# GpSimd's unread product behind each indirect transfer left out, and every stage's place in the order written anew

## The chip, the cores and the metric

The kernel runs on one core of a Trainium2 chip. The metric is the device time of one execution in microseconds (us); three runs of the kernel before gave a median of 625.24 us (623.81 to 627.07). The engines are named as the profile names them: PE is TensorE (its weight loads, PEld, overlap the matmuls), DVE is VectorE, ACT is ScalarE, POOL is GpSimd, SP is SyncE, which here only issues DMAs. A "q" behind a name stands for the engine's own instruction queue.

## What is computed

Eight sequences (batches) of 1024 tokens with 128 features go through one transformer block: a modulated layer norm, linear attention with a five-tap convolution and an output gate, a residual, a second modulated layer norm, and a mixture of eight experts of which each token takes two.

```
h = layernorm(x) * (1 + ca) + sa
q, k, v, gate = h @ Wq.T, h @ Wk.T, h @ Wv.T, h @ Wg.T     # 8 heads of 16, rotary q and k
num = q @ (k.T v) * scale + sum(v);  den = q . sum(k) * scale + S
x = x + ga * (((num / den) + conv5(v)) * gate) @ Wo.T
h = layernorm(x) * (1 + cb) + sb
probs = softmax((h @ Wg + bg) / 5);  two largest, divided by their sum
x = x + gb * sum over the two experts of gate_e * (gelu(h @ W1[e] + b1[e]) @ W2[e] + b2[e])
```

## The kernel before, in words

Each batch passes through some 90 stages with names: `xT`, `qkv`, `kv`, `out` and so on for attention, `choose`, `prefix` and `place` for routing, `scat`, `xg`, `xsT`, `l1`, `l2`, `ost`, `gat`, `comb`, `fin` for the experts. There is no loop nest over stages. A table `AT` gives each stage a tick inside its batch, `BEGIN[b]` (for expert stages `BEGIN_EXPERTS[b]`) is added, and `schedule` hands the stages to each engine in the order of the sums. So every engine has one fixed instruction stream that mixes several batches, an instruction waits with semaphores for what it needs, and whatever stands behind a waiting instruction waits too. Ticks are no times: only their order matters.

The experts work on sorted tokens. For each batch:

- DVE works out the destination row of each of the 2048 (token, choice) pairs (`place`, the last of it L786, with the ready signal at L787).
- POOL scatters the normalised tokens into a DRAM buffer `x_sort`, 16 indirect DMAs of 128 rows (`scat`, L675).
- SP loads groups of four sorted tiles back (`xg`, L318), and one tile of first-layer weights for each of 23 tiles (`w`, L310), into a ring of 16 whose slot frees when ACT has applied the gelu of the tile 16 before.
- PE transposes (`xsT`, L466), multiplies with the first layer (`l1`, L478), ACT applies the gelu (L605), PE multiplies with the second layer (`l2`, L492). ACT drains the result (L613) and stores it to a DRAM buffer `o_sort` (L621).
- When all six stores of the batch have landed, POOL gathers the rows back in token order, 16 indirect DMAs (`gat`, L686). DVE adds the two choices (`comb`, L881 and L884), applies the residual (`fin`, L890 and L893), SP stores the output (L323).

POOL's stream also holds, twice for each batch, the power and the product of a layer norm (`pow1`, `pow2`; L643 and L645), which ACT waits for before it can normalise.

Behind each of the 256 indirect DMAs POOL runs `breathe` (L651): the product of two 128x8 tiles into a tile `rest` that nobody reads. From the second one on, it first waits on `s_rest` for the one before it to be complete.

A semaphore increment is written as `.then_inc(s, 1)` on the instruction whose completion it tells; PE's last matmul of a group carries the one that ACT or DVE waits for.

Of the kernel before, what the change touches and what calls it, by code (L numbers as in the profile page):

```python
# [9 lines left out]
ALU = mybir.AluOpType  # L10
# [3 lines left out]
P = 128  # L14
# [6 lines left out]
J = S // P  # L21
# [14 lines left out]

BEGIN = [0, 208, 387, 592, 792, 1000, 1196, 1396]
BEGIN_EXPERTS = [0, 208, 408, 613, 812, 1013, 1207, 1406]  # L40
AT = {"load": -217, "zero": 143, "stat1_0": -129, "stat1_1": -109, "pow1": -86, "app1_0": -62, "app1_1": -11,
# [19 lines left out]
EXPERTS = ("w", "xg", "xsT", "l1", "l2", "oev", "ost", "gat", "b2", "comb", "fin", "store")  # L61
BY_TICK = sorted((at + (BEGIN_EXPERTS if name.partition("_")[0] in EXPERTS else BEGIN)[b], b, k, name)
                 for k, (name, at) in enumerate(AT.items()) for b in range(B))

def schedule(stage):
    for _, b, _, name in BY_TICK:
        kind, _, n = name.partition("_")
        stage(b, kind, int(n) if n else 0)
# [20 lines left out]
def adaln_moe_kernel(nc, x, wqkvg, wo, wmod, c_t, lepe, w_route, b_route, w1_all, w2_all, b2, rope, consts, out):  # L89
    with ExitStack() as ctx:  # L90
        def sb(name, shape, dt=F32):
            return ctx.enter_context(nc.sbuf_tensor(name, shape, dt))
# [4 lines left out]
        def sem(name):  # L97
            return ctx.enter_context(nc.semaphore(name))
# [22 lines left out]
        tile_ids = consts_f[0:1, 4 * P + E * E + 2 * E:4 * P + E * E + 2 * E + TILES]  # L121
        before, every = sb("before", [P, P], F32R), sb("every", [P, P], F32R)
        zero = sb("zero", [P, GROUP * D])
        minus_half, rest = sb("minus_half", [P, J]), sb("rest", [P, J])
        var_eps = [sb(f"var_eps{i}", [P, J]) for i in range(2)]
        scratch = sb("scratch", [P, 1])
        mod = sb("mod", [P, 6, B])
# [19 lines left out]
        den, rden = sb("den", [P, J * HEADS]), sb("rden", [P, J * HEADS])  # L147
# [7 lines left out]
        logit, key = sb("logit", [P, J, E]), sb("key", [P, J, E])  # L155
# [13 lines left out]
        place = sb("place", [P, J * E])  # L169
# [32 lines left out]
        s_mod_ps, s_mod, s_chain = sem("s_mod_ps"), sem("s_mod"), sem("s_chain")  # L202
        s_gab_dram, s_gab, s_wog = sem("s_gab_dram"), sem("s_gab"), sem("s_wog")
        s_zero = [sem(f"s_zero{i}") for i in range(SORTS)]
        s_tri, s_rest = sem("s_tri"), sem("s_rest")
        s_x = [sem(f"s_in{i}") for i in range(2)]

        s_stats, s_mv, s_veps, s_pw, s_rstd = ([sem(f"{n}{i}") for i in range(2)]
# [48 lines left out]
        def group(b, g):  # L257
            return b * GROUPS + g
# [22 lines left out]
        def owners(engine, b, g):  # L281
            _, found = nc.values_load_multi_w_load_instructions(
                owner[b % LAG][0:1, g * GROUP:min((g + 1) * GROUP, TILES)], [engine], min_val=0, max_val=E - 1,
                skip_runtime_bounds_check_because="an owner is a sum of E - 1 comparisons")
            return found
# [349 lines left out]
        @block.gpsimd  # L635
        def _(pool):
            def deviation(b, n):
                if b == 0 and n == 0:
                    pool.wait_ge(s_set, SETS)
                if b >= 1:  # L640
                    pool.wait_ge((s_xn, s_xn2)[n], CH * b)
                pool.wait_ge(s_veps[n], b + 1)
                pool.tensor_tensor(rstd[n][:, :], var_eps[n][:, :], minus_half[:, :], ALU.pow).then_inc(s_pw[n], 1)  # L643
                pool.wait_ge(s_pw[n], b + 1)
                pool.tensor_tensor(shift[n][:, :], minus_mean[n][:, :], rstd[n][:, :], ALU.mult).then_inc(s_rstd[n], 1)  # L645

            def breathe():

                if rests[0] > 0:
                    pool.wait_ge(s_rest, rests[0])  # L650
                pool.tensor_tensor(rest[:, :], minus_half[:, :], minus_half[:, :], ALU.mult).then_inc(s_rest, 1)  # L651
                rests[0] += 1

            rests = [0]
            def stage(b, kind, n):
                i = b % 2
                if kind == "pow1":
                    deviation(b, 0)
                elif kind == "pow2":
                    deviation(b, 1)  # L660
                elif kind == "vT" and b == 0:
                    pool.wait_ge(s_w["small"], 6 * 16)
                    pool.wait_ge(s_gab, 32)
                    pool.tensor_tensor(wo_g[:, :, :], ga, wo_f[:, :].unsqueeze(1).to_broadcast([P, B, D]),
                                       ALU.mult).then_inc(s_wog, 1)
                elif kind == "scat":
                    if n == 0:
                        pool.wait_ge(s_slot, b + 1)
                        if b < SORTS:
                            pool.wait_ge(s_zero[b], 16 * GROUPS)  # L670
                        else:
                            pool.wait_ge(s_xsT, group(b - SORTS + 1, 0))
                    for k in range(TOP):
                        at = slots[b % LAG][:, k * J + n:k * J + n + 1]
                        pool.indirect_dma_start(x_sort[b % SORTS], bass.IndirectOffsetOnAxis(ap=at, axis=0), xn2[i][:, n, :],  # L675
                                                None).then_inc(s_scat[b % SORTS], 16)
                        breathe()
                elif kind == "gat":
                    if n == 0:
                        for r in range(O_RING):  # L680
                            pool.wait_ge(s_os[r], 16 * len(range(r, group(b + 1, 0), O_RING)))
                        if b >= 1:
                            pool.wait_ge(s_comb, J * b)
                    for k in range(TOP):
                        at = slots[b % LAG][:, k * J + n:k * J + n + 1]
                        pool.indirect_dma_start(og[:, k, n, :], None, o_sort[i],  # L686
                                                bass.IndirectOffsetOnAxis(ap=at, axis=0)).then_inc(s_gat[n], 16)
                        breathe()

            schedule(stage)  # L690

        @block.vector
# [287 lines left out]
```

## Time and profile before

| what | value |
|---|---|
| median of three runs | 625.24 us |
| the profiled execution | 628.03 us, its span 626.2 us |
| busy: PE, DVE, ACT, POOL | 454.2, 343.1, 313.3, 377.2 us |
| indirect DMAs on POOL: scatters, gathers | 128 at 1107 ns, 128 at 1012 ns (mean) |
| the unread products | 256 at 285 ns (mean), 72.9 us |

The span runs from the first to the last instruction of the profiled execution. Busy time is the union of an engine's instructions; a matmul's end is modelled. "<-" names what an instruction waited for; "remote" in a wait, and "another core or an unknown queue" in the chain, are waits whose semaphore changed at a moment at which no instruction of the trace ends. There is only one core here.

### The profile page before, as it was taken

Reading aid. Unit: us, or ns where it says so; the run is one execution under the profiler, and the core shown is the slowest. Engines: PE = TensorE matmul, PEld = TensorE weight load, DVE = VectorE, ACT = ScalarE, POOL = GpSimd, SP = SyncE. Lnnn points to the kernel's source line nnn. Section 1 sums busy time; section 2 is a strip of 40 time slices with the busy share of each in tenths; the row PEclk is TensorE's granted clock in tenths of the full one; section 3 lists DMA queues with packets and bytes.
Section 4 is the critical chain, followed back from the end, with each engine's and each line's share of the span. In section 5 each row is a group of like instructions: output and inputs, shape, how many; then the busy total and the mean of one; then the engine's idle time right before and its main releaser. Section 6 shows DMA issues by size and latency. Waiting matters only on the chain.

```text
span 626.2 us, 10087 instructions
## 1 busy us (share of the span) xinstructions
PE 454.2 (73%) x2808; PEld 378.9 (60%) x2808; DVE 343.1 (55%) x1110; ACT 313.3 (50%) x805; POOL 377.2 (60%) x549
## 2 busy tenths in 40 slices
PE   2777676897999778979987689588956663874710
PEld 1454634875987667769857567487756553764500
DVE  3679795766747656768857756356514403103132
ACT  1554523747867366748665567264534341552300
POOL 1112385285487886786887757745683878066083
PEclk9979696798979988989989899775977886896955
DMA  6503035534665453636365535344344553652121
GB/s 236 218 1 135 11 98 156 170 105 134 181 224 177 124 157 110 199 105 197 101 211 159 157 95 162 97 140 118 117 138 135 170 174 96 215 169 88 69 76 42
DMA packets 59095, 85.57 MB, mean 137 GB/s; under 512 B 10072, under 2 KB 36832, under 8 KB 58784
## 3 DMA queue, kind: packets, MB, share of 16 engines
q1 hardware_dynamic: 43504, 54.95, 28.9%
q0 software_dynamic: 8192, 16.79, 9.0%
q10 hardware_dynamic: 7344, 13.17, 5.6%
q8 instruction: 25, 0.41, 0.3%
q14 instruction: 30, 0.25, 0.1%
HBM read 53.41 MB, written 31.47 MB: 136 GB/s over the span
## 4 chain that ended last, share of the span: by engine, by line
PE 42%; ACT 15%; another core or an unknown queue 14%; DVE 10%; issue 8%; POOL 8%; DMA 2%; ACTq 0%; SPq 0%; DVEq 0%; POOLq 0%
PE ps_hid L478 11%; PE ps_o L492 10%; ACT hid L605 5%; PE bank L371 3%; ACT xn L520 3%; POOL x_sort L675 3%; POOL og L686 2%; PE bank L399 2%; PE bank L415 2%; PE bank L424 2%; ACT conv L557 1%; PE ps_x L466 1%; PE bank L405 1%; PE ps_z L499 1%
## 5 line engine op out<-in xcount | busy, mean ns | idle before, releaser
L675 POOL DMA_INDIRECT x_sort<-xn,slots x128 | 141.8, 1107 | 82.2 <-DVEq L787 62.3
L686 POOL DMA_INDIRECT og<-o_sort,slots x128 | 129.5, 1012 | 80.6 <-DMA o_sort<-o_s 48.3
L605 ACT ACTIVATE hid<-ps_hid,w 128x128 f32<-128x128 f32 x368 | 104.9, 373 | 101.9 <-PE ps_hid L478 45.4
L492 PE MATMUL ps_o<-w_f,hid 128*128 x736 | 112.2, 305 | 58.2 <-ACT hid L605 36.2
L492 PEld LDWEIGHTS ps_o<-w_f,hid 128*128 128x128 f32 x736 | 102.4, 216 | 73.8 <-issue 72.2
L478 PE MATMUL ps_hid<-xs_t,w 128*128 128x128 f32 x736 | 111.8, 303 | 11.7 <-issue 6.7
L478 PEld LDWEIGHTS ps_hid<-xs_t,w 128*128 128x128 f32 x736 | 103.6, 217 | 18.6 <-issue 11.2
L881 DVE SCALAR_TENSOR_TENSOR u<-og,gate,ps_z 128x128 f32<-128x128 f32 x64 | 21.9, 342 | 99.7 <-remote 45.5
L651 POOL TENSOR_TENSOR rest<-minus_half 128x8 f32<-128x8 f32 x256 | 72.9, 285 | 5.8
L643 POOL TENSOR_TENSOR rstd<-var_eps,minus_half 128x8 f32<-128x8 f32 x16 | 27.2, 1700 | 67.0 <-DVE var_eps L708 67.0
L371 PE MATMUL bank<-wqkvg_f,h 128*128 128x384 f32 x128 | 52.1, 528 | 10.0 <-ACT v L545 4.7
L613 ACT ACTIVATE o_s<-ps_o 128x512 f32<-128x512 f32 (+1 forms) x48 | 28.0, 584 | 47.8 <-remote 33.9
L823 DVE TENSOR_TENSOR qk_cos<-bank,rope_f 128x256 f32<-128x256 f32 x64 | 26.7, 418 | 32.3 <-PE bank L371 17.6
L595 ACT ACTIVATE xs_t<-ps_x,mod 128x512 f32<-128x512 f32 (+1 forms) x48 | 37.1, 773 | 14.0 <-remote 6.3
L806 DVE SCALAR_TENSOR_TENSOR conv<-v_t,lepe_f,conv 128x1024 f32<-128x1024 f32 x32 | 40.4, 1263 | 2.0 <-ACT conv L557 1.6
L466 PE MATMUL ps_x<-consts_f,xg 128*128 128x128 f32 x184 | 32.2, 301 | 11.5 <-ACT xs_t L595 7.7
L371 PEld LDWEIGHTS bank<-wqkvg_f,h 128*128 128x128 f32 x128 | 22.5, 202 | 28.4 <-issue 11.3
L499 PE MATMUL ps_z<-b_f,gates_t 64*128 64x512 f32 x32 | 21.0, 741 | 19.4 <-DVE u L884 19.3
L466 PEld LDWEIGHTS ps_x<-consts_f,xg 128*128 128x128 f32 x184 | 24.4, 156 | 16.2 <-issue 11.2
L545 ACT ACTIVATE v<-bank 128x128 f32<-128x128 f32 x64 | 16.9, 280 | 33.4 <-DVE qk_sin L825 27.2
L520 ACT ACTIVATE xn<-xs,shift,rstd 128x128 f32<-128x128 f32 x64 | 26.2, 492 | 8.4 <-POOL shift L645 8.0
L520 ACT ACTIVATE xn<-x,shift,rstd 128x128 f32<-128x128 f32 x64 | 25.8, 495 | 3.1 <-POOL shift L645 3.1
(128 smaller groups left out, 706.4 us busy)
## 6 DMA issues: line engine op xcount, KB each, us to landing
w<-in_w_all SPq DMA_DIRECT2D x184, 129.0 KB
o_sort<-o_s ACTq DMA_DIRECT2D x48, 256.0 KB
xg<-x_sort SPq DMA_DIRECT2D x40, 256.0 KB
x_sort<-zero SPq DMA_DIRECT2D x24, 256.0 KB, 6.2
xs<-in_x SPq DMA_DIRECT2D x8, 512.0 KB
out<-y SPq DMA_DIRECT2D x16, 256.0 KB
x_sort<-xn,slots POOLq DMA_INDIRECT x128
og<-o_sort,slots POOLq DMA_INDIRECT x128
```

The costliest lines, as they stand in the source:

```text
L371: pe.matmul(of(f"qkv_{j}", b)[:, 0:3 * D], h1[i][:, t], wqkvg_f[:, 0:3 * D], start=True, stop=True)\
L466: last = pe.transpose(ps_x[:, t * P:(t + 1) * P], xg[k % XG_RING][:, t, :], ident)
L478: last = pe.matmul(ps_hid[k % 2][:, m % 2, h, :], w1[w % W_RING][:, h * P:(h + 1) * P], xs_t[g % XS_RING][:, t], start=True, stop=True)
L492: last = pe.matmul(ps_o[:, m % GROUP, :], hid[k % HID_RING][:, m % 2, h, :], second.rearrange("p e f -> p (e f)"), start=(h == 0), stop=(h ...
L520: last = act.activation(dst[:, j, :], src[:, j, :], ACT.Identity, bias=shift[n][:, j:j + 1], scale=rstd[n][:, j:j + 1])
L595: act.activation(xs_t[k % XS_RING][:, 0:many * P], ps_x[:, 0:many * P], ACT.Identity, bias=mod[:, 3, b:b + 1], scale=mod[:, 4, b:b + 1]).t ...
L605: last = act.activation(hid[k % HID_RING][:, m % 2, h, :], ps_hid[k % 2][:, m % 2, h, :], ACT.Gelu, bias=w[:, HID + h:HID + h + 1])
L613: act.activation(o_s[k % O_RING][:, 0:many, :], ps_o[:, 0:many, :], ACT.Copy).then_inc(s_oe, 1)
L651: pool.tensor_tensor(rest[:, :], minus_half[:, :], minus_half[:, :], ALU.mult).then_inc(s_rest, 1)
L675: pool.indirect_dma_start(x_sort[b % SORTS], bass.IndirectOffsetOnAxis(ap=at, axis=0), xn2[i][:, n, :], None).then_inc(s_scat[b % SORTS], 16)
L686: pool.indirect_dma_start(og[:, k, n, :], None, o_sort[i], bass.IndirectOffsetOnAxis(ap=at, axis=0)).then_inc(s_gat[n], 16)
L806: dve.scalar_tensor_tensor(conv[:, :], v_t[:, k:k + S], lepe_f[:, k:k + 1], conv[:, :], ALU.mult, ALU.add)\
```

## The change

`breathe`, its semaphore and its tile go, with both calls. The tables `BEGIN`, `BEGIN_EXPERTS` and `AT` get new numbers, so that the order of all engines is another. Work, tile sizes, rings and waits are the same otherwise. The lines below L651 move up by 8 to 10 (L675 becomes L667, L686 becomes L677).

```
-BEGIN = [0, 208, 387, 592, 792, 1000, 1196, 1396]
-BEGIN_EXPERTS = [0, 208, 408, 613, 812, 1013, 1207, 1406]
+BEGIN = [0, 201, 406, 610, 813, 1020, 1232, 1447]
+BEGIN_EXPERTS = [0, 238, 450, 668, 883, 1099, 1310, 1541]
...
-            def breathe():
-
-                if rests[0] > 0:
-                    pool.wait_ge(s_rest, rests[0])
-                pool.tensor_tensor(rest[:, :], minus_half[:, :], minus_half[:, :], ALU.mult).then_inc(s_rest, 1)
-                rests[0] += 1
-
-            rests = [0]
...
                         pool.indirect_dma_start(x_sort[b % SORTS], bass.IndirectOffsetOnAxis(ap=at, axis=0), xn2[i][:, n, :],
                                                 None).then_inc(s_scat[b % SORTS], 16)
-                        breathe()
...
                         pool.indirect_dma_start(og[:, k, n, :], None, o_sort[i],
                                                 bass.IndirectOffsetOnAxis(ap=at, axis=0)).then_inc(s_gat[n], 16)
-                        breathe()
```

POOL, at the end of the first batch's scatters, before: `x_sort0<-xn2_0` is a scatter, `rstd1` the power of the second layer norm of batch 1, `rstd0` that of the first layer norm of batch 2. Fourteen scatters stand ahead of the first row that is a power.

```order
L675 DMA x_sort0<-xn2_0,slots0 3072x128
L651 TENSOR_TENSOR rest<-minus_half 128x8 [waits s_rest]
L643 TENSOR_TENSOR rstd1<-var_eps1,minus_half 128x8 [waits s_veps1,s_xn2]
L645 TENSOR_TENSOR shift1<-minus_mean1,rstd1 128x8 [waits s_pw1]
L675 DMA x_sort0<-xn2_0,slots0 3072x128
L651 TENSOR_TENSOR rest<-minus_half 128x8 [waits s_rest]
```

The same place on POOL now:

```order
L667 DMA x_sort0<-xn2_0,slots0 3072x128 [waits s_zero0,s_slot]
L667 DMA x_sort0<-xn2_0,slots0 3072x128 x11
L643 TENSOR_TENSOR rstd1<-var_eps1,minus_half 128x8 [waits s_veps1,s_xn2]
L645 TENSOR_TENSOR shift1<-minus_mean1,rstd1 128x8 [waits s_pw1]
L667 DMA x_sort0<-xn2_0,slots0 3072x128 x4
```

The power stands behind twelve transfers in place of fourteen, and nothing else stands between the transfers.

POOL near the end, now (`x_sort3<-xn2_1` are the last batch's scatters, `og<-o_sort...` the gathers of the last four batches). Before, two gathers of batch 5 stood between the twelfth and the thirteenth scatter of the last batch, and a product behind every transfer.

```order
L643 TENSOR_TENSOR rstd1<-var_eps1,minus_half 128x8
L645 TENSOR_TENSOR shift1<-minus_mean1,rstd1 128x8
L667 DMA x_sort2<-xn2_0,slots1 3072x128 x2
L677 DMA og<-o_sort0,slots4 128x128 x16
L667 DMA x_sort3<-xn2_1,slots2 3072x128 x16
L677 DMA og<-o_sort1,slots0 128x128 x16
L677 DMA og<-o_sort0,slots1 128x128 x16
L677 DMA og<-o_sort1,slots2 128x128 x16
```

From the last power on POOL has nothing but transfers, 82 in a row, parted only where one waits for its data.

SP, at the last batch's first load of sorted tokens (`xg0<-x_sort3`), before; `w1_7` and so on are loads of first-layer weights, the ISA row ahead of each sets its address and holds the wait for the gelu that frees the slot.

```order
L323 DMA out<-y0 128x512 [waits s_y]
L310 ISA [waits s_gelu]
L310 DMA w1_7<-in_w1_all 128x258
L310 ISA [waits s_gelu]
L310 DMA w1_8<-in_w1_all 128x258
L282 TENSOR_LOAD owner2
L310 ISA [waits s_gelu]
L310 DMA w1_9<-in_w1_all 128x258
L318 DMA xg0<-x_sort3 128x512 [waits s_xsT,s_scat3]
```

The same place on SP now:

```order
L310 DMA w1_2<-in_w1_all 128x258
L310 ISA [waits s_gelu]
L310 DMA w1_3<-in_w1_all 128x258
L310 ISA [waits s_gelu]
L310 DMA w1_4<-in_w1_all 128x258
L318 DMA xg0<-x_sort3 128x512 [waits s_xsT,s_scat3]
L318 DMA xg1<-x_sort3 128x512 [waits s_xsT]
```

The load moved ahead of five weight loads, `w1_5` to `w1_9`, and the second one stands right behind it.

## Rows read from the trace of the kernel before

**Rows 1.** The page, part 1: busy us, share of the span, instructions of each engine.

```profile
PE 454.2 (73%) x2808; PEld 378.9 (60%) x2808; DVE 343.1 (55%) x1110; ACT 313.3 (50%) x805; POOL 377.2 (60%) x549
```

**Rows 2.** The page, part 4: the chain that ended last, shares by engine.

```profile
PE 42%; ACT 15%; another core or an unknown queue 14%; DVE 10%; issue 8%; POOL 8%; DMA 2%; ACTq 0%; SPq 0%; DVEq 0%; POOLq 0%
```

**Rows 3.** The chain in order of time: start us, us, what.

```profile
134.09 8.95 another core or an unknown queue
...
461.33 11.82 another core or an unknown queue
...
571.56 3.90 another core or an unknown queue
```

**Rows 4.** Timeline around 461 us: start us, us, engine line [idle before <-releaser].

```profile
460.55 1.14 PE L478 MATMUL ps_hid<-xs_t,w 128*128 128x128 f32 x8
...
472.21 0.98 POOL L686 DMA_INDIRECT og<-o_sort,slots  x1 [0.16 <-issue]
...
473.18 1.14 ACT L605 ACTIVATE hid<-ps_hid,w 128x128 f32<-128x128 f32 x4 [11.84 <-remote]
...
474.46 1.86 PE L492 MATMUL ps_o<-w_f,hid 128*128 x7 [9.60 <-ACT hid L605]
```

**Rows 5.** Timeline around 276 us, the same columns.

```profile
269.45 1.92 PE L439 MATMUL bank<-wr_f,h_t 128*128 128x8 f32 x16
...
276.25 1.68 POOL L643 TENSOR_TENSOR rstd<-var_eps,minus_half 128x8 f32<-128x8 f32 x1
277.02 0.23 DVE L724 TENSOR_TENSOR logit<-bank,br_f 128x64 f32<-128x64 f32 x1 [5.10 <-remote]
277.11 1.14 ACT L605 ACTIVATE hid<-ps_hid,w 128x128 f32<-128x128 f32 x4 [5.42 <-remote]
```

**Rows 6.** Busy time by stretch: stretch, its length, PE, PEld, DVE, ACT, POOL, PEclk, DMA, GB/s.

```profile
278.40:284.10 5.70, 5.70 (x27) 5.70 (x27) 5.08 (x21) 2.71 (x8) 5.10 (x8) 0.50 0.57 173
...
441.40:447.30 5.90, 5.90 (x43) 4.82 (x42) 5.23 (x15) 1.64 (x5) 5.31 (x8) 1.00 0.29 80
...
451.30:473.40 22.10, 11.78 (x80) 9.98 (x78) 3.65 (x15) 9.03 (x25) 19.42 (x32) 0.73 0.44 127
...
552.30:574.90 22.60, 12.36 (x80) 10.62 (x78) 5.23 (x12) 5.79 (x17) 19.85 (x32) 0.83 0.47 138
```

**Rows 7.** The page, part 5: POOL's groups: busy us, mean ns | idle before.

```profile
L675 POOL DMA_INDIRECT x_sort<-xn,slots x128 | 141.8, 1107 | 82.2 <-DVEq L787 62.3
L686 POOL DMA_INDIRECT og<-o_sort,slots x128 | 129.5, 1012 | 80.6 <-DMA o_sort<-o_s 48.3
...
L651 POOL TENSOR_TENSOR rest<-minus_half 128x8 f32<-128x8 f32 x256 | 72.9, 285 | 5.8
```

**Rows 8.** Timeline of POOL, the last run of 16 gathers.

```profile
594.16 0.99 POOL L686 DMA_INDIRECT og<-o_sort,slots  x1 [19.30 <-DMA o_sort<-o_s]
...
595.54 0.99 POOL L686 DMA_INDIRECT og<-o_sort,slots  x1 [0.16 <-issue]
...
615.71 0.99 POOL L686 DMA_INDIRECT og<-o_sort,slots  x1 [0.16 <-issue]
```

**Rows 9.** Timeline from 72 to 98 us, the first run of scatters.

```profile
73.97 2.02 POOL L675 DMA_INDIRECT x_sort<-xn,slots  x1 [0.17 <-issue]
...
90.78 0.20 DVE L708 TENSOR_SCALAR var_eps<-mv 128x8 f32<-128x8 f32 x1
...
96.50 2.17 POOL L643 TENSOR_TENSOR rstd<-var_eps,minus_half 128x8 f32<-128x8 f32 x1
```

**Rows 10.** Timeline of PE, the last batch's second transpose group.

```profile
543.14 0.66 PE L466 MATMUL ps_x<-consts_f,xg 128*128 128x128 f32 x4 [1.62 <-DMA xg<-x_sort]
```

**Rows 11.** Groups by line: busy us, mean ns of one | idle before.

```profile
L384 PE MATMUL bank<-v,qk 128*128 128x129 f32 x128 | 18.4, 304 | 0.3 <-DVE place L772 0.3
L392 PE MATMUL bank<-consts_f,qk 128*128 128x128 f32 x64 | 9.2, 284 | 3.3 <-DVE ksum_s L836 1.8 <-ACT conv L557 1.5
```

More of the change, by code:

```diff
@@ L35 @@
 FAR = -3e38
-BEGIN = [0, 208, 387, 592, 792, 1000, 1196, 1396]
-BEGIN_EXPERTS = [0, 208, 408, 613, 812, 1013, 1207, 1406]
-AT = {"load": -217, "zero": 143, "stat1_0": -129, "stat1_1": -109, "pow1": -86, "app1_0": -62, "app1_1": -11,
[19 rows of a table removed]
+BEGIN = [0, 201, 406, 610, 813, 1020, 1232, 1447]
+BEGIN_EXPERTS = [0, 238, 450, 668, 883, 1099, 1310, 1541]
+AT = {"load": -146, "zero": 79, "stat1_0": -132, "stat1_1": -123, "pow1": -76, "app1_0": -14, "app1_1": -11,
[19 rows of a table added]
 EXPERTS = ("w", "xg", "xsT", "l1", "l2", "oev", "ost", "gat", "b2", "comb", "fin", "store")
@@ L123, in adaln_moe_kernel @@
         zero = sb("zero", [P, GROUP * D])
-        minus_half, rest = sb("minus_half", [P, J]), sb("rest", [P, J])
+        minus_half = sb("minus_half", [P, J])
         var_eps = [sb(f"var_eps{i}", [P, J]) for i in range(2)]
@@ L204, in adaln_moe_kernel @@
         s_zero = [sem(f"s_zero{i}") for i in range(SORTS)]
-        s_tri, s_rest = sem("s_tri"), sem("s_rest")
+        s_tri = sem("s_tri")
         s_x = [sem(f"s_in{i}") for i in range(2)]
```

38 rows, old and new, of the table AT are left out of this document.

## The prediction

> **What bounds the kernel now.** I read the page's busy table first. No engine is full: PE, the busiest, works 73% of the span [rows 1]. So the end is set by waits, and the chain of waits says which. Next to PE's 42% stands an odd entry, "another core or an unknown queue", with 14% [rows 2], though there is only one core. In order of time it is 17 pieces, from 134.09 to 571.56 us, 85.4 us in all; the first, the longest and the last are in [rows 3].
>
> I then looked at what those pieces are. Around 461 us PE's eight l1 matmuls end at 460.55 + 1.14 = 461.69, yet the gelu that needs them starts at 473.18, after 11.84 us of idleness, and the next l2 group, which needs that gelu, leaves PE idle 9.60 us [rows 4]. Nothing else that the gelu needs is late, so what is missing is the semaphore increment of PE's last matmul. It comes just as POOL's sixteenth indirect transfer in a row ends (472.21 + 0.98 = 473.19). Around 276 us DVE's L724 and an ACT gelu have waited 5.10 and 5.42 us. The logit matmuls ended at 271.37, and both waits end within a microsecond of the start of POOL's power at 276.25, the first instruction behind a run of transfers [rows 5]. All 17 pieces read like this: a PE increment that reaches ACT or DVE late while POOL is in a run of transfers; 7 pieces (36.0 us) end at a power or at the end of a run, 10 (49.4 us) inside one.
>
> The stretches show the same from PE's side. In runs of four transfers PE is busy all the time (5.70 of 5.70, 5.90 of 5.90 us); in two runs of sixteen it is busy 11.78 of 22.10 and 12.36 of 22.60 us, about 0.54 [rows 6]. So a long run of transfers holds up PE's increments, and PE's partners with them. That makes POOL's stream, nominally off the path, the thing to reason about. What I infer but no row shows: whether the increments get through *because* of the products between the transfers, or merely as time passes. The change decides exactly that.
>
> **The change, part by part.** (1) *The products.* 256 go, 72.9 us of POOL's time, mean 0.285 us [rows 7]. In an unhindered run the period of a transfer is 1.38 us: 0.99 transfer, 0.02, 0.21 product, 0.16 issue gap (fifteen periods from 594.16 to 615.71 are 21.55 us, mean 1.44, with two longer transfers) [rows 8]. Two transfers without a product between them do not occur in this trace. I bound the new period from below by a transfer alone, 0.99 [rows 8], and from above by the longest shown, 2.02, beside heavy DVE work [rows 9]; I take 0.99 + 0.16 = 1.15, because the gap ahead of a transfer is the same 0.16 to 0.17 wherever one is issued.
>
> On the path this counts directly only once: the last batch's sixteen gathers, behind which only combine, residual and store remain. 15 periods x (1.15 - 1.38) = **-3.5 us** (ends: 15 x -0.39 = -5.9, and 15 x 0.64 = +9.6). Other runs have PE work beside them, and come under (4).
>
> By the products' mean, 0.285 against 0.21 where little DVE work runs, they spend 256 x 0.075 = 19 us being held up [rows 7, 8]. The Trainium skill ("SBUF — State Buffer", section "Who interferes with whom") says that DVE and GpSimd share one pair of ports as an exclusive lock, and that a DVE instruction with two SBUF inputs contends with a GpSimd instruction that reads SBUF. The trace agrees with a hold-up of that size. If the transfers take over the products' hold-up, the period is 1.15 + 0.075 = 1.22; term (4) would then be 7 us larger. I leave it out of the sum, since the bare transfers in [rows 8] lie at 0.99 with products and DVE work nearby.
>
> (2) *The first scatter run.* Batch 1's power started at 96.50, though the variance it needs was complete at 90.98 [rows 9]: 5.5 us behind transfers. Now it stands behind twelve instead of fourteen, with shorter periods, so it can start on its data: -5.5. Against that, PE now does batch 1's kv and qT groups ahead of the first batch's prefix: 18.4/8 = 2.3 and 9.2/8 = 1.1 us [rows 11], 3.4 in all, on the way to the first scatter. Net **-2.1 us** (ends -5.5 and +3.4).
>
> (3) *SP's order.* The last batch's first xg load moves ahead of five weight loads. PE waited 1.62 us for an xg of that batch [rows 10]: **-1.6 us** (ends -1.6 and 0). Each of the five loads now stands behind two xg issues; the weights they bring are for the third and later pairs of tiles, hidden by the transposes and l1 groups of the first. The last batch's scatters are also parted no longer by two gathers; those gathers come later, but the batch they serve has its combine behind a run anyway. The other moves change places among queues with slack: zero.
>
> No wait is added. POOL's wait on the product before goes; nothing waited for a product.
>
> (4) *PE's held increments.* This is the term that decides. Fourteen runs of ten or more transfers have PE work beside them, 12, 16, 14, 14, 12, 16, 12, 12, 16, 12, 16, 12, 20 and 16 long: 200 in all, mean 14.3. [Rows 3] put 85.4 us of held increments on the chain, 6.1 us a run. With a product behind every transfer, 10 of 17 holds ended inside a run; the other 7 ended where something other than a transfer came, at a power or at the end of a run. I conclude that an increment gets through when POOL does something other than start transfers. Without products, only the powers and the ends of runs are left for that. An increment that falls anywhere in a run then waits half of it on average: 14.3 x 1.15 / 2 = 8.2 us, once a run because what depends on it stops: 14 x 8.2 = 115. Against 85.4 that is **+29.7 us**. The ends: if holds are proportional to the time that transfers take and the products do nothing, they shrink by 1.15/1.38, 85.4 x (0.833 - 1) = -14.2; if each run costs its whole length, 14 x 16.4 = 230, +145. I take half because the two long runs of [rows 6] already cost PE 0.46 of their length.
>
> Sum: -3.5 - 2.1 - 1.6 + 29.7 = **+22.5 us** against the profiled execution's own 628.03, so 650.5. That execution is 2.8 above the median of the runs, 625.24; as a median I expect **648 us**. About 3 us, 0.5%, is what a measurement of this kernel can tell from no change.
>
> **The rivals.** *A, faster: the products do nothing for PE.* Holds go with the time POOL spends in transfers, and fewer, shorter periods shrink them. The sum is -3.5 - 2.1 - 1.6 - 14.2 = -21.4: 606.6 profiled, **604** as a median. For it: the holds that end inside a run end after several products, not after the next one, in 461 to 473 us only after sixteen [rows 4], so a product is at best a weak opening. Against it: short runs cost nothing and two runs of the same kind lose half of PE's time [rows 6].
>
> A variant of A is that the late increments are PE's own. The Trainium skill ("Perfetto Trace Analysis", section "Tensor Engine Instruction (MATMUL, LD_WEIGHTS)") says that the profile's end of a matmul is an estimate and that the increment leaves only when PSUM has acknowledged the writes. Then the 85.4 us would stay and only the three small terms count: 628.0 - 7.2 - 2.8 = **618**. The trace speaks against it: the same gelu follows the same eight matmuls at once in short runs, where PE is never idle [rows 6], and 11.84 us late in a long one [rows 4].
>
> *B, slower still: the transfers get no shorter.* If what parts two transfers takes the products' time, the period stays 1.38; the last gathers gain nothing and a run holds for 14.3 x 1.38 / 2 = 9.9 us, 14 x 9.9 = 138, +52.7. With -2.1 and -1.6 that is +49: **674**. For it: the scatters' mean of 1107 against the gathers' 1012 ns [rows 7] shows transfers stretch. Against it: 0.16 of gap at every transfer [rows 8].
>
> *Even.* Holds of 0.40 of a run (92 us) just eat the 7.2 us of small gains; within 0.5% needs 0.39 to 0.42. That is the point from which mechanism (4) decides the sign.
>
> **How the numbers follow.** Forecast 0.47; A and its variant 0.31; B 0.14; even 0.08. So faster 0.31, within 0.5% 0.08, slower 0.61. The forecast's own range is 632 to 671 (holds of 0.43 to 0.60 of a run). The range for 8 in 10 takes in A and B: 601 to 682, leaving out the far side of each and holds near a whole run.
>
> **What would show it.** In the profile after: a POOL period of 1.15 us inside runs, not 1.38; the "unknown queue" share of the chain near 115/650 = 18%, with its pieces ending at powers and ends of runs and hardly inside; PE busy below 0.5 in runs of sixteen; batch 1's second power starting on its data; no PE wait of 1.6 us for the last batch's xg. The forecast is wrong if the share falls to 12% or less, or if holds still end in the middle of runs of bare transfers: then the products opened nothing, and A is right. It is wrong upward if the period is 1.38 or if several increments in a row are held in one run.

## The result, and the profile after

The changed kernel is slower: a median of 663.75 us over ten runs, against 624.29 us over ten runs of the kernel before beside them. Ratios, here and below, are of the means of the fast runs, those within 1.5% of the fastest of their kernel: here 657.6 us (three runs) to 623.3 us (ten). That is 1.0549, with a 95% interval of 1.0474 to 1.0625, or about 34 us. The prediction had 648 us, in a range of 601 to 682. The profiled execution took 673.78 us, some 10 us above the median, with a span of 672.0 us.

The page of the kernel after: the busy table, the chain's shares by engine, and three of its groups (busy us, mean ns of one | idle before it, and what ended that).

```profile
PE 470.5 (70%) x2808; PEld 389.1 (58%) x2808; DVE 342.1 (51%) x1110; ACT 313.3 (47%) x805; POOL 294.6 (44%) x293
...
PE 42%; another core or an unknown queue 24%; DVE 11%; ACT 9%; POOL 5%; issue 5%; DMA 1%; ACTq 0%; POOLq 0%; DVEq 0%
...
L667 POOL DMA_INDIRECT x_sort<-xn,slots x128 | 136.6, 1067 | 128.8 <-DVEq L777 93.2
L677 POOL DMA_INDIRECT og<-o_sort,slots x128 | 124.3, 971 | 105.2 <-DVE u L874 67.9
L605 ACT ACTIVATE hid<-ps_hid,w 128x128 f32<-128x128 f32 x368 | 104.2, 374 | 102.2 <-remote 61.0
```

POOL lost 82.6 us of work against [rows 1], and the kernel got longer. The unknown queue's share of the chain rose from 14% [rows 2] to 24%. In order of time these are 26 pieces with 161.8 us, in place of 17 with 85.4; the list leaves out pieces under about 1 us, here and before. The longest of them (start us, us):

```profile
202.82 15.61 another core or an unknown queue
...
273.37 15.11 another core or an unknown queue
...
351.22 11.34 another core or an unknown queue
...
426.72 12.71 another core or an unknown queue
...
610.29 10.93 another core or an unknown queue
```

The timeline of the kernel after in a run of 18 transfers, 486.6 to 509.3 us (start us, us, engine line, in brackets the idle time before it and what ended that):

```profile
492.31 0.60 PE L431 MATMUL bank<-consts_f,xn 128*128 128x128 f32 x4
...
508.09 0.78 ACT L579 ACTIVATE h_t<-bank,mod 128x512 f32<-128x512 f32 x1 [10.95 <-remote]
508.31 0.94 POOL L677 DMA_INDIRECT og<-o_sort,slots  x1 [0.30 <-issue]
508.92 3.58 PE L439 MATMUL bank<-wr_f,h_t 128*128 128x8 f32 x16 [10.11 <-ACT h_t L579]
512.39 0.88 ACT L605 ACTIVATE hid<-ps_hid,w 128x128 f32<-128x128 f32 x3 [3.52 <-remote]
512.64 0.23 DVE L714 TENSOR_TENSOR logit<-bank,br_f 128x64 f32<-128x64 f32 x1 [20.43 <-PE bank L439]
```

It is the picture of [rows 4], longer. PE's transposes of L431 ended at 492.91, and the ACT instruction that needs only them started at 508.09, 15.2 us later. PE then sat idle for 10.11 us, and DVE for 20.43. The gelu at 512.39 waited for PE work that had ended at 495.06, and it was released 3.1 us after the run's last transfer had ended (508.31 + 0.94 = 509.25). PE's increments came out in the order in which they were made, as the trace's semaphore updates show: those made at 489.88, 492.48, 492.92, 493.97, 495.06 and 498.81 us arrived at 495.98, 503.84, 508.07, 510.90, 512.37 and 512.46.

Busy time by stretch, the columns of [rows 6]: one run of four transfers and two of sixteen gathers.

```profile
144.10:149.00 4.90, 4.90 (x35) 4.01 (x33) 4.13 (x10) 4.90 (x16) 3.93 (x4) 1.00 1.00 353
556.80:576.90 20.10, 10.97 (x63) 9.04 (x61) 5.48 (x12) 4.69 (x13) 15.52 (x16) 0.73 0.54 157
600.50:620.80 20.30, 10.88 (x67) 9.36 (x66) 5.39 (x12) 4.01 (x11) 15.60 (x16) 0.83 0.55 168
```

Short runs still cost PE nothing. A run of sixteen now lets PE do 63 to 67 matmuls, where it did 80 before [rows 6].

POOL's last run of gathers, the counterpart of [rows 8]:

```profile
642.76 0.94 POOL L677 DMA_INDIRECT og<-o_sort,slots  x1 [21.98 <-DVE u L874]
644.01 0.94 POOL L677 DMA_INDIRECT og<-o_sort,slots  x1 [0.30 <-issue]
...
661.60 0.94 POOL L677 DMA_INDIRECT og<-o_sort,slots  x1 [0.30 <-issue]
```

The period of a bare transfer is 1.25 us (0.94 + 0.30): the transfer is a little shorter than beside a product, the issue gap is twice as long. So the product cost only 0.13 us of each undisturbed period.

### The profile page after: what moved, and what is told of

Its sections match the earlier page's. It is cut to its first block, busy times and chain, and to the rows that moved or that the text cites. A ratio compares the mean times of both kernels' runs of the same rounds, so it can differ in the third digit from the quotient of the medians.

```text
span 672.0 us, 9831 instructions
## 1 busy us (share of the span) xinstructions
PE 470.5 (70%) x2808; PEld 389.1 (58%) x2808; DVE 342.1 (51%) x1110; ACT 313.3 (47%) x805; POOL 294.6 (44%) x293
## 3 DMA queue, kind: packets, MB, share of 16 engines
q0 software_dynamic: 8192, 16.79, 8.4%
## 4 chain that ended last, share of the span: by engine, by line
PE 42%; another core or an unknown queue 24%; DVE 11%; ACT 9%; POOL 5%; issue 5%; DMA 1%; ACTq 0%; POOLq 0%; DVEq 0%
PE ps_o L492 11%; PE ps_hid L478 9%; PE bank L371 4%; ACT hid L605 2%; POOL x_sort L667 2%; PE bank L384 2%; PE ps_x L466 2%; POOL og L677 2%; PE bank L405 2%; ACT v_t L553 2%; PE ps_z L499 2%; ACT xn L520 2%; PE bank L439 2%; PE bank L424 1%
## 5 line engine op out<-in xcount | busy, mean ns | idle before, releaser
L667 POOL DMA_INDIRECT x_sort<-xn,slots x128 | 136.6, 1067 | 128.8 <-DVEq L777 93.2
L677 POOL DMA_INDIRECT og<-o_sort,slots x128 | 124.3, 971 | 105.2 <-DVE u L874 67.9
L492 PE MATMUL ps_o<-w_f,hid 128*128 x736 | 114.0, 306 | 38.3 <-issue 15.2
L371 PE MATMUL bank<-wqkvg_f,h 128*128 128x384 f32 x128 | 54.9, 554 | 11.0 <-ACT v L545 8.4
L613 ACT ACTIVATE o_s<-ps_o 128x512 f32<-128x512 f32 (+1 forms) x48 | 28.1, 585 | 30.2 <-remote 19.0
L371 PEld LDWEIGHTS bank<-wqkvg_f,h 128*128 128x128 f32 x128 | 24.2, 214 | 28.3 <-ACT v L545 12.9
L384 PE MATMUL bank<-v,qk 128*128 128x129 f32 x128 | 25.2, 370 | 15.9 <-DVE logit L714 11.4
L439 PE MATMUL bank<-wr_f,h_t 128*128 128x8 f32 x128 | 19.9, 292 | 19.2 <-ACT h_t L579 19.2
L384 PEld LDWEIGHTS bank<-v,qk 128*128 128x128 f32 x128 | 23.4, 279 | 16.7 <-issue 16.6
L439 PEld LDWEIGHTS bank<-wr_f,h_t 128*128 128x128 f32 x128 | 19.8, 244 | 20.5 <-ACT h_t L579 20.5
```

The source lines that it names most:

```text
L371: pe.matmul(of(f"qkv_{j}", b)[:, 0:3 * D], h1[i][:, t], wqkvg_f[:, 0:3 * D], start=True, stop=True)\
L384: last = pe.matmul(of("kv", b)[:, 0:D + 1], qk[:, j, D:2 * D], v[:, j, :], start=(j == 0), stop=(j == J - 1))
L439: last = pe.matmul(of("logit", b)[:, j * E:(j + 1) * E], h2_t[:, j * P:(j + 1) * P], wr_f[:, :], start=True, stop=True)
L492: last = pe.matmul(ps_o[:, m % GROUP, :], hid[k % HID_RING][:, m % 2, h, :], second.rearrange("p e f -> p (e f)"), start=(h == 0), stop=(h ...
L677: pool.indirect_dma_start(og[:, k, n, :], None, o_sort[i], bass.IndirectOffsetOnAxis(ap=at, axis=0)).then_inc(s_gat[n], 16)
```

## The experiments

There are two theories of why the products help, and one that they are beside the point:

- **O, opening**: a product is something other than a transfer, and lets PE's increments through. This is the inference on which my forecast's term (4) rests.
- **S, spacing**: the increments form a line that moves on more slowly the closer POOL's transfers follow each other. What is in the gap does not matter.
- **P, plan**: the new tables cost the time, not the missing products.

Ratios are to runs of the kernel before on the same chip. "Holds" is the sum of the chain's unknown-queue pieces in the profiled execution. "Late waits" is all idle time of ACT and DVE that the view of waits puts down to "remote", on the chain or off it; it tells whether increments are still late where the chain has moved elsewhere. "Period" is the median from one transfer's start to the next inside runs, worked out from the trace.

| kernel | tables | between two transfers | period us | holds us | late waits us | median us | ratio (95%) |
|---|---|---|---|---|---|---|---|
| after | new | nothing | 1.27 | 161.8 | 247.2 | 663.75 | 1.055 (1.047 to 1.063) |
| e2 | old | nothing | 1.27 | 148.4 | 297.4 | 679.27 | 1.082 (1.068 to 1.095) |
| e4 | old | two products every fourth | 1.30 | 90.8 | 206.7 | 640.26 | 1.019 (1.011 to 1.028) |
| before | old | one product | 1.41 | 85.4 | 180.5 | 624.29 | 1 |
| e1 | new | one product | 1.41 | 86.1 | 184.9 | 615.48 | 0.982 (0.972 to 0.992) |
| e7 | new | one of 128x64, none in the last run | 1.51 | 28.1 | 120.5 | 574.84 | 0.932 (0.922 to 0.943) |
| e11 | new | one of 128x96, none in the last run | 1.56 | 0 | 7.7 | 577.22 | 0.955 (0.941 to 0.969) |
| e5 | old | one of 128x128 | 1.60 | 0 | 2.0 | 588.84 | 0.956 (0.946 to 0.966) |
| e3 | old | two products | 1.67 | 0 | 0 | 611.70 | 0.974 (0.966 to 0.982) |
| e9 | old | 32 satisfied waits, no product | 1.81 | 0 | 0 | 615.82 | 1.017 (0.994 to 1.040) |

The largest entry of late waits in the kernel after, then that of e11 (the waiting group, what it waited for, us in all, times, longest us):

```profile
ACT hid L605 <- remote: 61.0, 14, 13.1
```

```profile
ACT gates_t L588 <- remote: 3.7, 2, 1.9
```

### The products or the plan: e1 and e2

e1 is the changed kernel with `breathe()` put back behind both transfers, e2 the kernel before with this taken out:

```
-            def breathe():
...
-                        breathe()
```

> The changed kernel's tables with the product and its wait put back behind all 256 transfers. If the products' absence costs the time (theories O, each product opens the way for PE's increments, and S, the transfers' spacing counts): 625 to 640 us, the chain's share of 'another core or an unknown queue' back from 24% to 13 to 16%, period 1.38 us. If the new order costs it (theory P): 655 us or more, share above 20%.

> The kernel before with its own tables, the products left out. O and S: 655 to 690 us, share of the unknown queue 20 to 28%, period 1.25 us, because its order was not even made for bare transfers. P: 600 to 622 us, since POOL only gets faster. Rival A of the prediction (products do nothing for PE) gives the same as P: about 604.

The chain's shares of e1, then of e2:

```profile
PE 46%; ACT 16%; another core or an unknown queue 15%; issue 8%; POOL 7%; DVE 6%; DMA 1%; ACTq 0%; POOLq 0%; DVEq 0%
```

```profile
PE 34%; another core or an unknown queue 23%; DVE 16%; ACT 14%; issue 8%; POOL 3%; DMA 2%; ACTq 0%; POOLq 0%; DVEq 0%; SPq 0%
```

P falls, and so does rival A. With products the new tables are 1.8% faster than the old ones (e1: below the range that I gave); without them 1.0549/1.0817 gives 2.5%. Leaving the products out costs 8.2% under the old tables and 1.0549/0.9822, 7.4%, under the new. The change is a loss of about 8% and a gain of about 2% together.

### More time between transfers: e3, e4 and e5

e3 calls `breathe()` twice behind each transfer. e4 calls it twice behind every fourth. e5 makes the one product larger:

```
-                pool.tensor_tensor(rest[:, :], minus_half[:, :], minus_half[:, :], ALU.mult).then_inc(s_rest, 1)
+                half = minus_half[:, :].unsqueeze(1).to_broadcast([P, 16, J])
+                pool.tensor_tensor(rest[:, :, :], half, half, ALU.mult).then_inc(s_rest, 1)
```

> The kernel before with two products behind each transfer, so the period grows from 1.38 to about 1.75 us. S: holds shrink strongly, the unknown queue's share falls from 14% to 3 to 7%, 40 to 60 us of holds gone and some 5 us more in the last 16 gathers, so 570 to 610 us unless POOL itself (256 x 1.75 = 448 us) becomes the bound. O: one more opening in each gap, share 8 to 12%, 605 to 625. If only the moment of run ends counts (my forecast's own mechanism): runs longer by a quarter, holds longer, 635 to 660.

> The kernel before with two products behind every fourth transfer and none behind the others: 128 products, the mean period stays about 1.39 us, but three of four gaps are bare. S (the mean rate counts): 615 to 635 us, share 12 to 16%. O (each gap with a product lets increments through): three quarters of the openings are gone, 645 to 670, share 20 to 24%.

> The kernel before with one product of 128x128 in place of the one of 128x8 behind each transfer: still one instruction and one wait in each gap, but about 0.46 us of it, so the period is about 1.63 us as with two products. S (the time between transfers counts): no late PE increments, the unknown queue gone from the chain as with two products, 608 to 616 us. O (the number of products counts): holds as in the kernel before, share 11 to 15%, and 256 longer gaps on POOL, 625 to 640 us.

The chain's shares of e3:

```profile
POOL 60%; issue 14%; DVE 9%; PE 8%; ACT 4%; DMA 3%; POOLq 0%; DVEq 0%; ACTq 0%
```

The unknown queue is gone from the chain, more than either theory had expected, and POOL's own stream is now the path. The increments are not merely late off the path: no late wait is left at all, and no PE increment in the trace comes over 0.2 us late. The time, 611.70 us, lies in O's range and 2 us above S's, which had made an exception for POOL as the path. e5 does the same with half the products, 19 us below S's range and 36 below O's. It is faster than e3: its period is shorter, and POOL is the path all the more. Its chain's shares:

```profile
POOL 70%; issue 9%; DVE 7%; PE 6%; ACT 4%; DMA 2%; POOLq 0%; DVEq 0%; ACTq 0%
```

POOL's timeline in e5, and its last run of gathers but one by stretch:

```profile
507.31 0.98 POOL L687 DMA_INDIRECT og<-o_sort,slots  x1 [0.16 <-issue]
508.30 0.42 POOL L652 TENSOR_TENSOR rest<-minus_half 128x128 f32<-128x128 f32 x1
508.88 0.99 POOL L687 DMA_INDIRECT og<-o_sort,slots  x1 [0.16 <-issue]
```

```profile
523.40:549.20 25.80, 18.29 (x135) 15.40 (x133) 8.34 (x18) 12.88 (x38) 23.14 (x32) 0.97 0.47 154
```

At a period of 1.57 us PE does 135 matmuls beside sixteen gathers, against 80 before [rows 6], in a run only 3.2 us longer. That the holds depend on how many products there are is out.

e4's share came as S had it (15%), but its time is 5 us above S's range and 5 below O's. Its mean period did not stay that of the kernel before: over the last run of gathers it is 1.40 us against 1.44. So e4 does not tell whether the mean rate alone counts, or also how evenly it is spread.

### Time without a product: e6 and e9

e6 and e9 take the product out and put 10 or 32 waits on a semaphore that has long reached its value behind each transfer:

```
-                        breathe()
+                        for _ in range(32):
+                            pool.wait_ge(s_set, SETS)
```

> The kernel before with ten semaphore waits that are long satisfied in place of each product: POOL's sequencer spends time between two transfers, POOL itself executes nothing there. S: if the period comes to 1.5 us or more, the share of the unknown queue is below 5% and the time 605 to 620 us; if the period stays near 1.25, 660 to 690 as without products. O: whatever the period, no instruction opens the way: share above 20%, 660 or more.

> The kernel before with 32 satisfied semaphore waits behind each transfer and no product. At 43 ns a wait they last longer than the transfer beside them (32 x 0.043 = 1.4 us), so the period should come to 1.5 to 1.8 us although POOL executes nothing between two transfers. S (time between transfers): late PE increments gone or nearly so, unknown queue below 4% of the chain, 580 to 625 us. O (a product has to run there): share above 18%, 670 or more.

e6 told nothing on spacing: ten waits fit beside a transfer, the period stayed at 1.27 us and the holds at 163.4. Its two runs took 692.13 and 716.44 us; why it is slower than e2 stays open. In e9 the waits outlast the transfer. POOL's timeline, then the chain's shares:

```profile
509.25 0.97 POOL L671 DMA_INDIRECT x_sort<-xn,slots  x1 [0.68 <-issue]
511.07 0.97 POOL L671 DMA_INDIRECT x_sort<-xn,slots  x1 [0.84 <-issue]
512.90 0.97 POOL L682 DMA_INDIRECT og<-o_sort,slots  x1 [0.86 <-issue]
```

```profile
issue 47%; POOLq 19%; PE 13%; DVE 7%; POOL 7%; ACT 4%; DMA 3%; ACTq 0%; DVEq 0%
```

POOL executes nothing for 0.84 us, and no hold is left on the chain and no late wait off it. This is what O forbids. The time, 615.82 us, is no better than before, since POOL's queue with a period of 1.81 us is now most of the path.

### What in a transfer holds the increments: e8, e10 and e12

These are three cuts of the changed kernel's transfers, all with bare gaps. e8 halves the columns of the gathers, e10 takes 64 of the 128 rows of every scatter and gather, e12 takes 16:

```
-                        at = slots[b % LAG][:, k * J + n:k * J + n + 1]
+                        at = slots[b % LAG][0:P // 8, k * J + n:k * J + n + 1]
```

> The changed kernel, bare transfers, with gathers of 64 columns in place of 128: the same 128 rows (descriptors) in each gather, half the bytes; what it gathers is not what the reference wants (the upper halves of the gathered tile keep old values and the rows are half rows). If it is the writing of 128 descriptors that holds PE's increments: period and holds in runs of gathers as in the changed kernel (period 1.25, PE busy 0.4 to 0.6 in runs of 16), 650 to 670 us. If it is the moving of the data: lateness in the runs of gathers falls by half or more while that in runs of scatters stays, 625 to 645 us.

> The changed kernel, bare transfers, with every scatter and gather cut to 64 of its 128 rows; the other rows are neither scattered nor gathered, so half of the tokens keep old values. If the time that POOL spends writing a transfer's rows sets the hold: a transfer takes 0.5 to 0.7 us and the same bare gap of 0.30 is a larger part of the period, so the unknown queue falls to 0 to 8% of the chain and the time to 560 to 610 us. If the number of transfers per us sets it (a fixed cost of each): more transfers in a shorter time, holds as dense as now, share 18 to 28%, 630 us or more.

> The changed kernel, bare transfers, with every scatter and gather cut to 16 of its 128 rows; the other rows are neither scattered nor gathered. With 64 rows a transfer still took 0.89 to 0.92 us and the chain's holds fell from 162 to 104 us. If the rows that a transfer writes are what holds PE's increments: holds fall on to 0 to 40 us (share 0 to 6%) although the period stays near 1.15, and the time to 580 to 625 us. If a transfer holds them by its fixed part, whatever it writes: share 14% or more, 640 us or more.

| kernel | period us | holds us | late waits us | median us |
|---|---|---|---|---|
| after | 1.27 | 161.8 | 247.2 | 663.75 |
| e8, half the gathers' bytes | 1.26 | 155.4 | 266.0 | 657.10 |
| e10, half the rows | 1.20 | 104.0 | 254.5 | 650.16 |
| e12, an eighth of the rows | 1.15 | 136.2 | 283.3 | 667.99 |

POOL's timeline in e12, and its chain's shares:

```profile
599.64 0.85 POOL L677 DMA_INDIRECT og<-o_sort,slots  x1 [0.30 <-issue]
600.79 0.85 POOL L677 DMA_INDIRECT og<-o_sort,slots  x1 [0.30 <-issue]
```

```profile
PE 47%; another core or an unknown queue 20%; DVE 10%; ACT 9%; issue 9%; POOL 3%; DMA 1%; ACTq 0%; POOLq 0%; DVEq 0%
```

An eighth of the rows shortens a transfer from 0.94 to 0.85 us only, and the holds stay. e10 lay between its two expectations (share 16%), and e12 decided. The late waits say the same of all three: none is below the 247 us of the changed kernel, so e10's shorter holds do not mean that fewer increments were late. It is not the rows, nor half of the gathers' bytes, but something that each transfer does whatever its size. What that is stays open. Two things were the same in all three cuts, and no run varies them: the page counts 8192 packets on POOL's DMA queue (q0), 32 a transfer, and each transfer adds 16 to its semaphore.

### A version that beats both: e7 and e11

The changed tables, a longer product, and none behind the last sixteen gathers, which have no PE work beside them:

```
+                half = minus_half[:, :].unsqueeze(1).to_broadcast([P, 8, J])
+                pool.tensor_tensor(rest[:, :, :], half, half, ALU.mult).then_inc(s_rest, 1)
...
+                        if b < B - 1:
+                            breathe()
```

> The changed kernel's tables with one product of 128x64 (about 0.33 us, period about 1.50) behind every transfer but the last 16 gathers. S: between 1.38 (85 us of holds in the chain) and 1.64 (none): 10 to 40 us of holds, and 2 us less in the last gathers: 580 to 600 us. O: holds as with the short product (86 us), 612 to 625 us.

> As the kernel with the changed tables and 128x64 products, with 128x96: period about 1.54 to 1.57 in place of 1.48. S: the remaining 28 us of holds in the chain fall to 0 to 8, POOL's stream grows by 240 x 0.05 to 0.08 = 12 to 20 us and bounds the rest: 568 to 582 us, about even with 574.8. O: 590 or more.

The chain's shares of e7, its last run of gathers but one by stretch, and the chain's shares of e11:

```profile
POOL 37%; PE 26%; issue 10%; ACT 10%; DVE 9%; another core or an unknown queue 5%; DMA 1%; POOLq 0%; ACTq 0%; DVEq 0%
```

```profile
514.70:538.70 24.00, 19.69 (x138) 17.48 (x138) 5.54 (x12) 13.19 (x38) 21.30 (x32) 0.93 0.54 171
```

```profile
POOL 65%; issue 10%; PE 9%; DVE 9%; ACT 4%; DMA 2%; POOLq 0%; ACTq 0%; DVEq 0%
```

e7 takes 574.84 us, 6.8% less than the kernel before and 5 us below the range that S gave. At its period POOL and PE share the path and 28 us of holds are left on it; off it increments are still late, with 120.5 us of late waits in all. With e11's longer product the holds are gone, the late waits come to 7.7 us, and POOL is most of the path; the two medians are close.

## Why the prediction was right in sign and short in size

**The bound was read rightly.** The held PE increments, a share of the chain that names no engine, decided both the sign and most of the size.

**Term (4) was undersized.** I priced one hold of half a run for each of fourteen long runs, 115 us in all, with a period of 1.15. Measured were 161.8 us in 26 pieces at a period of 1.25. 14 pieces with 109.4 us end at or behind a run's end, 12 with 52.4 inside a run. That the first figure is near my 115 is luck: the 14 pieces stand behind eleven runs, not one behind each of fourteen. With the measured period and the new order's runs, 210 transfers in fourteen, the same working gives 210 x 1.25 / 2 = 131 us. What it lacked beside that is that a run holds more than one increment of the path. It also let a hold end with the run, where the increments come up to 3.1 us after it. That variant was the one named at the end of the prediction ("several increments in a row are held in one run").

**Its reason was wrong.** I had concluded that an increment gets through when POOL does something other than start transfers. e9, with nothing in the gap, and e5, with half of e3's products, show that it is the time between transfers that counts, and not what runs in it. The traces would have told it. Of the PE increments that are over 1.5 us late, most arrive behind a run (43 before, 63 after), but inside runs they arrive while a transfer is running far more often than between two: 26 to 3 before, 30 to 7 after. The working also put the longest hold, at 461.33 us, among the ten that end inside a run, though it ends with the run's last transfer [rows 4]; it is nine with 37.6 us inside, and eight with 47.8 at a power or at the end of a run. And the 12 pieces inside bare runs are a sign that the prediction had named: the products open nothing. That A is then right does not follow, as the time that the products take was doing the work. Where products and time go together, as in this change, the wrong reason gives the right sign, and that is luck; it would have missed e7.

**A term was missing: PE's clock.** The view of the cores, before and after:

```profile
core 0: 626.2 us, clock 0.858
```

```profile
core 0: 672.0 us, clock 0.812
```

PE idles more in the holds, its mean granted clock falls, and the same 2808 matmuls take 470.5 us in place of 454.2 [rows 1]. Added up from the whole chain, PE has 285.3 us of it in place of 262.5. How much of this is the clock's is not shown: e12, at a mean of 0.809, needs 459.6 us for as many matmuls. On the other side ACT, issue, POOL and DMA lose 34, 17, 11 and 6 us of the chain, since the path now runs through holds where it ran through them, and DVE gains 14. So 77 us more of holds made 46 us of span. That the forecast came within 16 us of the median is in part such a cancelling: 47 us too little of holds, and nothing taken off for the work that they replace.

**Term (1).** The period fell to 1.25, not 1.15: I had taken over the 0.16 us gap behind a product, and behind a transfer it is 0.30. The last fifteen periods take 18.84 us in place of 21.55 [rows 8], -2.7 for the -3.5 predicted. The transfers did not take over the products' hold-up: they got shorter on the mean, 1107 to 1067 and 1012 to 971 ns against [rows 7]. They are longer where DVE is busy: in the first run twelve scatters average 1.23 us beside a DVE that is busy 0.91 of the time, against 0.95 in the quiet last run. That agrees with the Trainium skill ("SBUF — State Buffer", section "Who interferes with whom"), by which the two engines share a pair of ports as an exclusive lock. Which DVE instructions lengthen a transfer is not shown.

**Term (2), about right.** The first run of the kernel after, the counterpart of [rows 9]:

```profile
78.41 1.51 POOL L667 DMA_INDIRECT x_sort<-xn,slots  x1 [0.30 <-issue]
...
91.97 0.17 DVE L698 TENSOR_SCALAR var_eps<-mv 128x8 f32<-128x8 f32 x1
...
95.03 1.67 POOL L643 TENSOR_TENSOR rstd<-var_eps,minus_half 128x8 f32<-128x8 f32 x1
```

The second scatter starts 4.4 us later (kv and qT stand ahead, 3.4 predicted), and the power 1.5 us earlier, for -2.1. It still waits 2.9 us behind transfers, since twelve of them beside a busy DVE have a period of 1.51.

**Term (3).** The wait of 1.62 us for the last batch's xg [rows 10] is gone: no transpose group of the kernel after waits for a DMA. What it is worth by itself can't be told beside the holds; the tables together gain 11 us (e1), more than the 3.7 of my two small terms.

**The rivals.** A needed holds that shrink with the transfers' time; e2 rules it out. Its variant, that the late increments are PE's own, falls too: the Trainium skill ("Perfetto Trace Analysis", section "Tensor Engine Instruction (MATMUL, LD_WEIGHTS)") has the end of a matmul as an estimate, but in e3, e5, e9 and e11 the same matmuls are followed without any such piece in the chain, and with 8 us of late waits at most. B needed a period of 1.38; it is 1.25.

## What to carry to other kernels

An entry of the chain that names no engine is a lead, not noise: look at which producer's increments come late, and what another engine was doing at all such moments. A wait that does no work can earn its place: before a useless-looking instruction goes, ask what the time that it takes keeps apart, and price its absence by the stretches in which that time is already shortest. Then look for its best length; here 0.1 us more of it, and none in the last run, took off 5% (e7 against e1), and its removal cost 7 to 8%. And do not judge by the chain alone how much of a cause is left: in e7 the holds on the chain are a third of those of e1, the late waits still two thirds.

## What the runs showed of the hardware

- In runs of twelve and more indirect transfers that start some 1.15 to 1.51 us apart, PE's semaphore increments reach ACT and DVE late: by up to 17.3 us in the run of 18 shown above, and there in the order in which they were made. In a run of four, PE was busy all the time (4.90 of 4.90 us).
- ACT's and DVE's own increments were never over 1 us late in these runs, but for two of DVE's in e10 (2.9 and 1.1 us).
- The late waits fall as the period grows: 247 to 300 us at 1.27, 207 at 1.30, 181 and 185 at 1.41, 121 at 1.51, 8 at 1.56, 2 at 1.60, none at 1.67 and 1.81.
- Neither half the gathers' bytes (266 us) nor an eighth of all rows (283 us) makes them less, and a gap without a product (e9) serves as well as one with it.
- An indirect transfer of 16 rows holds POOL for 0.85 us, one of 128 rows for 0.94.
- Two bare transfers in a row stand 0.30 us apart, and a transfer behind a product 0.16 us from it.
